# Attention denominators by two products with a tile of ones and a row reciprocal, in place of eight transposes

### What does this kernel compute?

```python
def _L0_gnn_ref(x, wq, wk, wm, bm):          # wm is adj (256 x 256)
    q = jnp.einsum('c,bcn->bn', wq, x)
    k = jnp.einsum('c,bcn->bn', wk, x)
    scores = q[:, None, :] + k[:, :, None]
    scores = jnp.where(scores > 0, scores, NEG_SLOPE * scores)
    att = jax.nn.softmax(scores, axis=-1)
    agg = jnp.einsum('bcn,bmn->bcm', x, att)
    out = jnp.einsum('oc,bcm->bom', wm, agg) + bm[None, :, None]
    return jax.nn.relu(out)
...
x = _layernorm(x + _L0_gnn_ref(x, L0_gnn_wq, L0_gnn_wk, adj, L0_gnn_bm), axis=-1)
x = _layernorm(x + _L1_gnn_ref(x, adj, ...), axis=-1)   # two kernel matrices (cosine, Gaussian), mixed, times values
x = _layernorm(x + _L2_gnn_ref(x, adj, adj, L2_gnn_bias), axis=-1)
x = _layernorm(x + _L3_gnn_ref(x, adj, ...), axis=-1)   # as L1
```

### What does the change do?

A tile of ones is added. ScalarE rounds the sum of the four attention tiles to its high part and VectorE makes the low part, both in the row buffer XS, free at that time; two products of the tile of ones with these parts put the sum over all partitions on every partition. VectorE inverts the whole 128 x 512 row from PSUM and multiplies the aggregated tiles by it, reading them straight from PSUM. The two groups of four transposes, the reduction, the small reciprocal, the spreading and ScalarE's two copies go. On TensorE the fourth aggregation comes ahead of the sums, and on VectorE the second half of `split_x` moves behind the squares.

```diff
+        ones = sbuf("ones", [P, P], F32R)
...
             def softmax_sums(s, j):
-                pe.wait_ge(att_sum[s], j * 3 + 3)
-                for t in range(FT):
-                    last = flip(squares(psum[s][:, 2, :])[:, t, :], squares(ATT[s][0])[:, t, :])
-                last.then_inc(s_done[s], 1)
-
-            def sum_rows(s, j):
-                pe.wait_ge(smat_ready[s], j + 1)
-                for t in range(FT):
-                    last = flip(psum[s][:, 1, t * P:(t + 1) * P], squares(M[s][:, 3, :])[:, t, :])
-                last.then_inc(rb_done[s], 1)
+                pe.wait_ge(sumh_ready[s], j + 1)
+                mm(psum[s][:, 2, :], ones[:], XS[s][:, 0, :], start=True, stop=False)
+                pe.wait_ge(suml_ready[s], j + 1)
+                mm(psum[s][:, 2, :], ones[:], XS[s][:, 1, :], start=False, stop=True).then_inc(s_done[s], 1)
...
                 aggregate(r, jn, (2,))                    # TensorE, seam_slot
+                aggregate(r, jn, (3,))
                 gram(s, js, l, 1, 1, (0,))
                 softmax_sums(r, jn)
-                aggregate(r, jn, (3,))
-                gram(s, js, l, 1, 1, (1, 2))
-                sum_rows(r, jn)
-                gram(s, js, l, 1, 1, (3, 4, 5))
+                gram(s, js, l, 1, 1, (1, 2, 3, 4, 5))
...
-            def spread_sums(s, j):                        # ScalarE
-                act.wait_ge(rsum_ready[s], j + 1)
-                run(squares(M[s][:, 3, :]), rsum[s][:].unsqueeze(2).to_broadcast([P, FT, P])).then_inc(smat_ready[s], 1)
+            def split_sum(s, j):
+                act.wait_ge(att_sum[s], j * 3 + 3)
+                run(XS[s][:, 0, :], ATT[s][0]).then_inc(sumh_ready[s], 1)
...
-            def copy_agg(s, j):
-                for o, bank in enumerate((3, 0)):
...
-                    run(M[s][:, 1 + o, :], psum[s][:, bank, :]).then_inc(agg_copied[s], 1)
...
                 copy_gram(s, js, l, 0)                    # ScalarE, seam_slot
+                split_sum(r, jn)
                 if l:
                     split_x(s, js + 1)
                 shift_x(r, jn)
-                spread_sums(r, jn)
-                copy_agg(r, jn)
...
-            def sum_squares(s, j):                        # VectorE
+            def split_sum(s, j):
+                dve.wait_ge(sumh_ready[s], j + 1)
+                low(XS[s][:, 1, :], ATT[s][0], XS[s][:, 0, :]).then_inc(suml_ready[s], 1)
+
+            def reciprocal_row(s, j):
                 dve.wait_ge(s_done[s], j + 1)
-                own(s, j, nc.vector.reduce_sum(att_total[s][:], squares(psum[s][:, 2, :]), AX.X))
-                nc.vector.reciprocal(rsum[s][:], att_total[s][:]).then_inc(rsum_ready[s], 1)
+                nc.vector.reciprocal(M[s][:, 3, :], psum[s][:, 2, :]).then_inc(rrow_ready[s], 1)
 
             def scale_agg(s, j):
-                dve.wait_ge(rb_done[s], j + 1)
-                for o in range(NT):
-                    dve.wait_ge(agg_copied[s], j * 2 + (o + 1))
-                    tt(M[s][:, 1 + o, :], psum[s][:, 1, :], M[s][:, 1 + o, :],
+                dve.wait_ge(rrow_ready[s], j + 1)
+                for o, bank in enumerate((3, 0)):
+                    dve.wait_ge(agg_done[s], j * 2 + (o + 1))
+                    tt(M[s][:, 1 + o, :], psum[s][:, bank, :], M[s][:, 3, :],
                        ALU.mult).then_inc(scaled_ready[s], 1)
...
                 square(s, js, l, 0, 1)                    # VectorE, seam_slot
                 square(s, js, l, 0, 0)
-                sum_squares(r, jn)
+                split_sum(r, jn)
                 if l:
-                    split_x(s, js + 1)
+                    split_x(s, js + 1, (0,))
+                reciprocal_row(r, jn)
                 scale_agg(r, jn)
                 add_x(r, jn)
                 square(s, js, l, 1, 1)
                 squares_g(s, js, l)
                 square(s, js, l, 1, 0)
                 squares_l(s, js, l)
+                if l:
+                    split_x(s, js + 1, (1,))
```

More of the change, by code:

```diff
@@ L99, in gnn_stack @@
         b_col = [sbuf(f"b_col{s}", [P, FT]) for s in range(2)]
-        att_total = [sbuf(f"att_total{s}", [P, FT]) for s in range(2)]
-        rsum = [sbuf(f"rsum{s}", [P, FT]) for s in range(2)]
         stats = [sbuf(f"stats{s}", [P, NT, 6]) for s in range(2)]
@@ L166, in gnn_stack @@
         kmat_ready = sems("kmat_ready")
-        rsum_ready = sems("rsum_ready")
+        sumh_ready = sems("sumh_ready")
         kb_done = sems("kb_done")
@@ L179, in gnn_stack @@
         agg_done = sems("agg_done")
-        smat_ready = sems("smat_ready")
-        rb_done = sems("rb_done")
-        agg_copied = sems("agg_copied")
+        suml_ready = sems("suml_ready")
+        rrow_ready = sems("rrow_ready")
         scaled_ready = sems("scaled_ready")
@@ L628, in start @@
                 prepare(6)
-                sum_rows(0, 0)
                 mirror(6)
@@ L943, in start @@
                 attention_end(0, 0)
+                split_sum(0, 0)
                 prepare(3)
@@ L951, in start @@
                 shift_x(0, 0)
-                spread_sums(0, 0)
                 prepare(6)
-                copy_agg(0, 0)
                 mirror(6)
@@ L1086, in _ @@
             dve.wait_ge(ident_ready, 1)
+            ts(ones[:], ident[:], 0.0, 1.0, ALU.mult, ALU.add)
             dve.wait_ge(adj_t_done, 1)
@@ L1237, in split_att, with split_x @@
                 low(ATL[s][t], ATT[s][t], ATH[s][t]).then_inc(atl_ready[s], 1)
-            def split_x(s, j):
-                for n in range(NT):
+            def split_x(s, j, tiles=range(NT)):
+                for n in tiles:
                     dve.wait_ge(xh_ready[s], j * 2 + (n + 1))
@@ L1398, in start @@
                 prepare(4)
-                sum_squares(0, 0)
+                reciprocal_row(0, 0)
                 prepare(5)
```

### What does the profiler show before the change?

How to read it: one execution, slowest core, us unless ns; L and a number is a source line. 1 busy time by engine, 2 the same in 40 slices (tenths; PEclk the granted TensorE clock), 3 DMA queues, 4 the chain that set the end, 5 groups by cost and what they waited for, 6 DMA issues and landing times.

```text
span 1946.3 us, 30735 instructions
## 1 busy us (share of the span) xinstructions
PE 1919.0 (99%) x11260; PEld 1660.8 (85%) x11260; DVE 1552.4 (80%) x4175; ACT 1289.1 (66%) x2524; POOL 137.4 (7%) x199
## 2 busy tenths in 40 slices
PE   7999999999999999999999999999999999999998
PEld 6888888888888888888888888888888888888886
DVE  5678788888888888878888888888878888888886
ACT  5566757576675766757576675866667576675754
POOL 0000010100000000010100001000000100001010
PEclk9999999999999999999999999999999999999999
DMA  4100010000101000010000101001010000101000
GB/s 151 55 12 12 1 44 1 12 33 8 37 1 44 1 12 34 1 44 1 12 33 12 34 1 44 1 12 33 1 44 1 24 21 12 33 1 44 1 12 33
DMA packets 23655, 44.45 MB, mean 23 GB/s; under 512 B 2640, under 2 KB 2896, under 8 KB 23504
## 3 DMA queue, kind: packets, MB, share of 16 engines
q1 hardware_dynamic: 23504, 42.48, 6.5%
HBM read 25.70 MB, written 16.78 MB: 22 GB/s over the span
## 4 chain that ended last, share of the span: by engine, by line
PE 93%; ACT 3%; DVE 2%; DMA 1%; issue 1%; SPq 0%; POOLq 0%; POOL 0%; DVEq 0%; ACTq 0%
PE psum L487 18%; PE psum L520 17%; PE psum L353 11%; PE psum L361 8%; PE psum L559 6%; PE psum L552 6%; PE psum L553 6%; PE psum L444 6%; PE psum L357 5%; PE psum L535 3%; PE psum L448 3%; PE psum L601 2%; ACT full L728 2%; PE psum L602 1%; PE psum L608 1%; ACT zs L728 1%
## 5 line engine op out<-in xcount | busy, mean ns | idle before, releaser
L520 PE MATMUL psum<-zs,xs 128*128 128x512 f32 x1024 | 287.2, 393 | 0.1
L728 ACT ACTIVATE zs<-psum 128x512 fp32r<-128x512 f32 (+1 forms) x456 | 230.4, 531 | 81.3 <-PE psum L361 39.0
L1074 DVE TENSOR_TENSOR zs<-psum,zs 128x512 fp32r<-128x512 f32 (+1 forms) x456 | 253.8, 607 | 19.8 <-ACT zs L728 19.7
L520 PEld LDWEIGHTS psum<-zs,xs 128*128 128x128 f32 x1024 | 192.3, 188 | 39.0 <-DVE zs L1074 0.3
L361 PE MATMUL psum<-ident,full 128*128 128x128 f32 x1348 | 197.1, 276 | 9.9 <-DMA full<-in_L_gnn_wk_dram 4.9
L361 PEld LDWEIGHTS psum<-ident,full 128*128 128x128 f32 x1348 | 153.7, 141 | 53.2 <-ACT full L728 20.0
L520 PE MATMUL psum<-zs,vs 128*128 128x512 f32 x512 | 158.1, 390 | 0.0
L728 ACT ACTIVATE full<-full,last_shift,last_rstd 128x512 f32<-128x512 f32 x63 | 48.0, 809 | 152.4 <-DVE last_shift L1186 147.9
L444 PE MATMUL psum<-vs,zs 128*128 128x512 f32 x512 | 140.6, 397 | 0.5 <-ACT vs L728 0.5
L353 PE MATMUL psum<-vs,zs 128*128 128x512 f32 x512 | 138.6, 393 | 0.7 <-ACT zs L728 0.7
L728 ACT ACTIVATE full<-psum 128x512 f32<-128x512 f32 x192 | 106.5, 587 | 48.1 <-PE psum L520 48.1
(11 more groups left out here) (196 smaller groups left out, 4744.2 us busy)
## 6 DMA issues: line engine op xcount, KB each, us to landing
full<-in_x_dram SPq DMA_DIRECT2D x32, 512.0 KB, 4.7
out_dram<-full SPq DMA_DIRECT2D x31, 512.0 KB, 3.0
full<-in_L_gnn_W_lang_dram SPq DMA_DIRECT2D x2, 1024.0 KB, 5.3
full<-in_L_gnn_W_grav_dram SPq DMA_DIRECT2D x2, 1024.0 KB, 7.1
full<-in_L_gnn_W_O_dram SPq DMA_DIRECT2D x2, 1024.0 KB, 7.0
full<-in_L_gnn_W_V_dram SPq DMA_DIRECT2D x2, 1024.0 KB, 6.1
out_dram<-full SPq DMA_DIRECT2D x2, 256.0 KB, 2.0
full<-in_adj_dram SPq DMA_DIRECT2D x1, 256.0 KB, 2.8
```

Source lines behind the costliest of these rows:

```text
L520: last = mm(bank, x[s][:, e, cols], both_kinds(s, lo, e), start=(part == 0 and n == 0), stop=(part == 1 and n == 5))
L728: return nc.scalar.activation(dst, src, func, **kw)
L1074: return tt(dst, src, plain(hi), ALU.subtract)
```

### How long did it take before?

| | before |
|---|---|
| median of 3 runs (lowest to highest) | 1948.31 us (1947.93 to 1948.96) |
| the profiled execution: its time / its span | 1948.12 us / 1946.3 us |
| TensorE matmul busy | 1919.0 us (99%), 11260 instructions |
| VectorE busy | 1552.4 us (80%), 4175 instructions |
| ScalarE busy | 1289.1 us (66%), 2524 instructions |
| GpSimd busy | 137.4 us (7%), 199 instructions |
| chain that ended last | PE 93%, ACT 3%, DVE 2%, DMA 1%, issue 1% |
| granted TensorE clock | 0.999 |

### Faster or slower?

The edit cost 5.7% of the run time.

| | before | after |
|---|---|---|
| median of 4 runs (lowest to highest) | 1948.12 us (1947.72 to 1948.96) | 2058.6 us (2056.91 to 2060.39) |
| span of the profiled execution | 1946.3 us | 2056.9 us |
| TensorE matmul busy | 1919.0 us (99%) | 1932.9 us (94%) |
| VectorE busy | 1552.4 us | 1655.7 us |
| ScalarE busy | 1289.1 us | 1260.2 us |

The changed kernel is slower: ratio 1.0568, 95% interval 1.0555 to 1.058, 110.5 us.

A forecast was written before the change was run, and what follows sets the result against it. TensorE, busy 99%, was taken to bound the kernel; its saving only lengthens the wait for a chain coming 2.0 us later a slot, 62 us over 31 slots, giving 2010 us, range 1933 to 2055.

The forecast's parts named there:

- the saving there is 0.46 us a slot: On TensorE in each seam slot: two transpose groups cost 0.92 us, two products 0.46; saving 0.46 us a slot, 15 us.
- The chain has no slack: From scaling to second symmetrising: reciprocal time beyond 0.95 us delays the chain 1.8 to 3.3 us, likeliest 2.0 a slot.
- The reciprocal takes 2.7 to 4.3 us: On VectorE, the reciprocal of 512 columns: about 2.7 us from 5 ns a column, with up to 4.3 allowed.
- The sum: Over 31 slots: later chain costs 56 to 102 us, likeliest 62 us; TensorE's saving only lengthens the wait.
- The moved half of `split_x`: On VectorE, second half of `split_x` put behind the squares: the prediction states no cost for it.
- The upper bound of 2055 us: Whole kernel: slow end of the predicted range 1933 to 2055 us; a slower result had chance 0.63.
- The strongest way to the other side: VectorE's reciprocal runs like the 0.69 us reduction; scaling starts 0.3 us earlier, time about 1937 us; chance of faster 0.34.

### Why the direction was right and the size wrong

The change replaces eight transposes, a 128 x 4 reciprocal and ScalarE's copies by two products and a reciprocal of the whole 128 x 512 row. It made the kernel 110.5 us slower, 1948.1 to 2058.6 us. The main cause is the length of that reciprocal, 3.36 us. It lies whole on the chain from the attention sums to a group of four transposes, the second symmetrising, in each of the 31 seam slots of the steady run (the stretches in which one batch goes through layer 1 or 3 and the next through the attention), and TensorE, which works in order, waits there. With a copy of 0.69 us in its place and nothing else changed the kernel took 1948.85 us, so all of the loss hangs on it.

- **TensorE bounds the kernel, and the saving there is 0.46 us a slot.** Right in size: with the copy, TensorE's busy time fell by 13.1 us (forecast 15). It was worth nothing in time there: what TensorE waits for came only 0.20 us earlier a slot, and another wait, told below, took that back.
- **The chain has no slack, so that what the reciprocal takes beyond 0.95 us is lost whole.** Right. The changed kernel shows 31 new waits of 2.9 us for ScalarE ahead of the second symmetrising, 90.1 us; 0.46 us of each is the saving, the other 2.4 to 2.5 us are 3.36 - 0.95. (Beside its 0.95 the prediction writes 809.25 us for the sums, which would give 1.00; traced in one slot of each kernel, they came 0.92 us ahead of the old start of the scaling, 2.14 against 3.06 us behind the last addition of the attention tiles.) With half of the columns inverted the waits were of 1.6 us and the time 1991.4 us, between 1948.9 us with none and 2034.3 us with all and the clock held up: two steps of 42.5 and 43.0 us.
- **The reciprocal takes 2.7 to 4.3 us, likeliest near 2.95.** The bounds held, though no row stood behind the 4.3. The likeliest value was 0.41 us short: 31 times that is 13 us. The 5 ns a column between one and four columns was too low; between 256 and 512 columns it is 6.25 ns. The Trainium skill ("VectorE: DVE Perf Modes", section "First, the fixed hardware budget") says that the reciprocal is an iterated division with a repeat count; the trace agrees that it isn't an operation of ordinary rate, since 512 columns take 3.36 us where a copy of the same row takes 0.69.
- **The sum held only the wait.** This is the step that failed and put the time outside the range: what a hole does to TensorE's clock was put at nothing, without a reason. A hole in TensorE's work also costs clock behind it: the granted clock fell to 1.2 GHz behind 16 of the 31 holes, for about 3.4 us in 14 of them (0.51 from 862.90 to 866.20 us) and twice as long in two (0.51 from 456.50 to 463.50 us). With the holes filled by twelve unused products each, the clock stayed up behind all 31 and the kernel took 2034.3 us, so the clock was 24.3 us of the loss, about 1.5 us for each fall.
- **The moved half of `split_x` was taken as free.** The change puts the second of VectorE's two subtractions that make the low part of x behind the squares. That isn't free: in every second seam slot it runs just as GpSimd computes the inverse deviation, which then takes 1.16 us instead of 0.69. The same shows in the changed kernel, where GpSimd's mean there rose from 0.69 to 0.91 us. With the copy in place of the reciprocal this cost 6.8 us (1948.85 against 1942.02 us with that half put later).

So the measured loss divides into 86.2 us with the clock held up (1948.1 to 2034.3) and 24.3 us of clock; the forecast had 62 for the first and nothing for the second. The 86.2 can be added up from the traces: the second symmetrising comes 2.47 us later behind the last addition (10.25 us against 7.78), which is 76.6 us over 31 slots; the meeting with GpSimd is about 6.8; and at the start, where one more reciprocal of a row runs, TensorE's waits for VectorE grew by 2.2 us (3.3 to 5.5). That is 85.6. The upper bound of 2055 us was made from a reciprocal of 4.3 us with no clock loss, and so left no room for the 110.5 us that one of 3.36 made with it.

The strongest way to the other side, a reciprocal as fast as a reduction and a time of about 1937 us, was tried with the copy: 1948.85 us. That estimate failed too. The chain came only 0.20 us nearer, 6.2 us over 31 slots, where 0.3 to 0.45 a slot had been counted, and the meeting with GpSimd took that back; with the meeting removed it was 1942.0 us, a gain of 0.3%. Where the rest of the 15 us went is seen in TensorE's 31 waits of 0.24 us ahead of the second symmetrising, 7.5 us in all.

Left open: why the clock falls behind some holes of 2.9 us and not behind others. Behind the waits of 1.6 us, with half of the columns inverted, it never fell; behind those of 2.9 us in 16 of 31; and behind those of 3.35 us in 25 of 31, in the kernel before with nothing but its small reciprocal replaced by that of the row (2090.8 us). These are counts of one profiled execution each. The 16 are not spread evenly: the clock fell behind 13 of the 16 holes in slots with layer 1 and behind 3 of the 15 in slots with layer 3, and the three holes of layer 1 without a fall are those that follow these three. No run shows what makes that pattern.

### What carries over to other kernels?

When an operation on a small tile is swapped for the same one on a whole row, price it from its rate on a wide row: here the step from one to four columns gave 5 ns a column where wide rows take 6.25, and a reciprocal of a row took 3.36 us where a copy took 0.69. In this kernel the cheap order is to invert the small tile and then spread it. When work is taken off the bounding engine, what that engine waits for decides: here 13 us less work on TensorE gave nothing while one wait stayed and another grew, and 6 us once the second was gone. A hole on TensorE can be dearer than its length, as the clock may fall behind it: count that in, and look at the granted clock behind each hole.

### What did the runs show of the hardware?

- VectorE's reciprocal of fp32: 178 ns for 4 columns from SBUF; from PSUM 1758 ns for 256 and 3358 for 512; a copy of 512 columns from PSUM 692 ns.
- The granted clock in the 4 us behind a hole in TensorE's work: full behind all 31 waits of 1.6 us; fallen behind 16 of 31 of 2.9 us and 25 of 31 of 3.35 us; full behind all 31 when twelve products filled the 2.9 us.
- GpSimd's 128 x 2 power took 1.16 us instead of 0.69 beside a VectorE subtraction with both inputs in SBUF. The Trainium skill ("GPSIMD Engine Reference", section "1. Specifications") says that GpSimd's SBUF interfaces are shared with VectorE and contended for by VectorE instructions with two SBUF inputs; the trace agrees, with 0.47 us here.
